# Linear attention: value and output weights folded, one 512-column context product per tile, fill units cut into single matmuls

**Profile.** One profiled execution on the slowest core, in us unless ns is written; L12 is line 12 of the kernel. 1 busy time (PEld: TensorE's weight loads), 2 busy tenths in 40 slices (PEclk: granted clock), 3 DMA queues, 4 the chain that ended last, 5 costly groups with the idle time before them and its releaser, 6 DMA issues. The chain is left out here.

```text
span 4012.2 us, 53332 instructions
## 1 busy us (share of the span) xinstructions
PE 3845.0 (96%) x20072; PEld 2236.0 (56%) x20072; DVE 2496.0 (62%) x4200; ACT 1413.2 (35%) x2537; POOL 771.1 (19%) x734
## 2 busy tenths in 40 slices
PE   8999999999999899999999999899999999999998
PEld 3444445554466577775677764455555555555564
DVE  0889965552257555557758558877767565655563
ACT  2988845552233211111114424211111133333232
POOL 1111111221101444436220101122112110000000
PEclk9999999999999999999999989999999999999999
DMA  5111121101110433311010022100010011111110
GB/s 194 53 40 53 50 75 35 32 30 61 42 38 23 177 136 105 123 41 77 1 71 1 1 109 63 62 22 22 21 43 22 16 55 37 37 37 38 42 37 24
DMA packets 133975, 215.54 MB, mean 54 GB/s; under 512 B 42576, under 2 KB 95056, under 8 KB 123104
## 3 DMA queue, kind: packets, MB, share of 16 engines
q1 hardware_dynamic: 133728, 212.19, 15.1%
HBM read 168.12 MB, written 44.04 MB: 53 GB/s over the span
## 5 line engine op out<-in xcount | busy, mean ns | idle before, releaser
L1345 PE MATMUL l3a_po<-l3a_wo,l3a_cT 128*128 128x512 f32 x512 | 229.5, 596 | 1.2 <-ACT l3a_cT L1546 1.2
L1345 PEld LDWEIGHTS l3a_po<-l3a_wo,l3a_cT 128*128 128x128 f32 x512 | 95.6, 190 | 119.9 <-issue 115.5
L851 DVE TENSOR_TENSOR x<-x,l1x_po 128x512 f32<-128x512 f32 (+1 forms) x154 | 88.3, 581 | 86.7 <-PE l1x_po L642 86.0
L1126 POOL TENSOR_TENSOR l3x_ws<-l3x_wq 128x256 f32<-128x256 f32 x16 | 13.5, 841 | 579.2 <-DMA l3x_wo<-in_L_xattn_Wo 378.6
L2849 POOL TENSOR_TENSOR l0x_q<-l0x_q,l0x_qi 128x512 f32<-128x512 f32 x64 | 65.4, 1044 | 298.3 <-DVE l0x_qi L3138 298.3
L1229 PE MATMUL l3x_pj<-kvT,l3x_ws 128*128 128x512 f32 x256 | 120.4, 602 | 2.3 <-DVE l3x_qT L1676 2.2
L1229 PE MATMUL l3a_pj<-kvT,l3a_ws 128*128 128x512 f32 x256 | 120.7, 605 | 1.6 <-DVE l3a_raw L1676 0.8
L1345 PE MATMUL l3x_po<-l3x_wo,l3x_cT 128*128 128x512 f32 x256 | 115.3, 593 | 0.7 <-ACT l3x_cT L1546 0.7
L1345 PE MATMUL l3x_pc<-l3x_wo,l3x_cT 128*128 128x512 f32 x256 | 115.2, 593 | 0.0
L2388 DVE TENSOR_SCALAR_CACHE_REDUCE l0a_keep<-l0a_keep,l0a_scalars 128x1376 uint16<-128x1376 uint16 x64 | 105.4, 1646 | 3.6 <-DVE l0a_scalars L2394 1.5
L1643 DVE TENSOR_TENSOR l3a_part<-l3a_raw,l3a_sinq 64x512 f32<-64x512 f32 x128 | 102.2, 799 | 4.0
(11 more groups left out here) (667 smaller groups left out, 9221.0 us busy)
## 6 DMA issues: line engine op xcount, KB each, us to landing
l1x_kb<-l1x_keys SPq DMA_DIRECT2D x32, 512.0 KB, 4.7
l1x_vb<-l1x_values SPq DMA_DIRECT2D x32, 512.0 KB, 3.4
l1x_keys<-l0a_kv SPq DMA_DIRECT2D x40, 256.0 KB, 2.0
fill_wk<-in_L_xattn_Wk SPq DMA_DIRECT2D x8, 1024.0 KB, 6.1
kvT<-in_L_xattn_Wv SPq DMA_DIRECT2D x8, 1024.0 KB, 5.6
l1x_values<-l0a_kv SPq DMA_DIRECT2D x32, 256.0 KB, 2.3
l1x_wq<-in_L_xattn_Wq SPq DMA_DIRECT2D x8, 1024.0 KB, 5.1
l1x_sbias<-in_L_xattn_bias SPq DMA_DIRECT2D x8, 1024.0 KB, 7.2
```

The lines of the kernel that those rows point to most:

```text
L851: nc.vector.tensor_tensor(dst, dst, src, ALU.add).then_inc(added, 1)
L1345: mm = pe.matmul(outs[t % 2][:, :], cT[:, h, t * P:(t + 1) * P], wo[:, u, h, :], start=h == 0, stop=h == GH - 1)
```

**Starting point.**

| what | value |
|---|---|
| timed, median of 3 runs | 4020.15 us (4013.19 to 4022.35) |
| profiled execution, span | 4012.2 us |
| TensorE busy over the span | 3845.0 us (96%) |
| VectorE / ScalarE / GpSimd busy | 2496.0 (62%) / 1413.2 (35%) / 771.1 us (19%) |
| mean granted TensorE clock | 0.989 |

**Computes.**

```python
q = einsum('oc,bcn->bon', Wq, x)                 # 512 x 512 per sample: 8 heads of 64 rows
kv = einsum('oc,bcn->bon', Wkv, context)
k, v = split(kv, 2, axis=1)
q = softmax(split_heads(q), axis=-2) * scale     # over the 64 rows of a head
k = softmax(split_heads(k), axis=-1)             # over the 512 positions
v = split_heads(v)
ctx = einsum('bhdn,bhen->bhde', k, v)
out = einsum('bhde,bhdn->bhen', ctx, q)
out = einsum('oc,bcn->bon', Wout, out.reshape(b, h * e, n)) + b_out[None, :, None]
mean, var = out.mean(axis=1), out.var(axis=1)    # over the 64 output channels
return (out - mean) * rsqrt(var + 1e-05) * g
```

**Patch.** Keys are multiplied by the context itself instead of by projected values: one product of 512 columns a tile, on the transposed context that another layer's fill already keeps in memory. The value weights and the output weights are multiplied once, ahead of the tiles, and the folded 64 x 64 matrix of each head is applied to that product in sixteen 64 x 64 matmuls. The value projection, its copy by ScalarE, the block-diagonal buffer and the lead-in's placeholder matmuls are gone. Keys and queries now have one bank pair each, without taking turns. The three fill units of a tile are split into pieces of one or two of their four steps, placed between transposes; one piece stands between the folded product and its application. VectorE's order moves with it.

```diff
-BEFORE, WITHIN = KC + 1, {(0, 1): 0, (2, 1): 1, (3, 1): 2}
+BEFORE, WITHIN, LAID = KC + 1, 3, (((0, 0, 1), (0, 1, 3)), ((0, 3, 4), (1, 0, 2)), ((1, 2, 3), (1, 3, 4)), ((2, 0, 1), (2, 1, 2)))
...
-        wv = st.sb("wv", [P, XHID])
+        wv = st.sb("wv", [P, XP, P])
+        w2 = st.sb("w2", [P, 2, XP, S])
...
-        v = st.sb("v", [P, 2, 2, KC, XHID])
...
-        cd = st.sb("cd", [P, 2, XP, P])
+        gT = st.sb("gT", [P, XHID])
...
-        pc = st.ps("pc", [P, 2, 2, P])
+        pc = st.ps("pc", [P, XHID])
...
-                        sp.wait_ge(v_ready, KC * n + KC + 1)
+                        sp.wait_ge(k_ready, KC * n + KC + 1)
...
                         pe.wait_ge(cx_loaded[u], 8 * (n + 2 - u))
                     if begun(n, c):
-                        pe.wait_ge(q_shifted, KC * n + c + 1)
+                        pe.wait_ge(k_exped, 8 * n + 2 * c + 1)
                     for b in range(2):
-                        mm = pe.matmul(pj[:, c % 2, b, :], wk[rows(b), c * P:(c + 1) * P], cx[rows(b), u, :],
+                        mm = pe.matmul(pj[:, 0, b, :], wk[rows(b), c * P:(c + 1) * P], cx[rows(b), u, :],
                                   start=True, stop=True)
                     mm.then_inc(k_ready, 1)
 
...
                     if c == 0:
                         pe.wait_ge(f.normed, n + 2)
                     if begun(n, c):
-                        pe.wait_ge(v_copied, KC * n + c + 1)
+                        pe.wait_ge(q_shifted, KC * n + c + 1)
                     for b in range(2):
-                        mm = pe.matmul(pj[:, (c + 1) % 2, b, :], f.xn[rows(b), c * P:(c + 1) * P], wq[rows(b), :],
+                        mm = pe.matmul(pj[:, 1, b, :], f.xn[rows(b), c * P:(c + 1) * P], wq[rows(b), :],
                                   start=True, stop=True)
                     mm.then_inc(q_ready, 1)
 
-                def values(n, u, c):
-                    pe.wait_ge(k_exped, 8 * n + 2 * c + 3)
-                    for b in range(2):
-                        mm = pe.matmul(pj[:, c % 2, b, :], cx[rows(b), u, c * P:(c + 1) * P], wv[rows(b), :],
-                                  start=True, stop=True)
-                    mm.then_inc(v_ready, 1)
+                def folded_weights():
+
+                    for h in range(XH):
+                        r = h % 2
+                        bank = pm if r else pc
+                        mm = pe.matmul(bank[:, (h // 2) * S:(h // 2 + 1) * S], wv[rows(r), h // 2, :], wo[rows(r), h // 2, :],
+                                       start=True, stop=True)
+                    mm.then_inc(w2_ready, 1)
 
                 def turn(n, u, c, i):
                     b = i % 2
...
                         mm = pe.transpose(f.pt[:, j * P:(j + 1) * P], src[:, j * P:(j + 1) * P], m.ident[:, :])
                     mm.then_inc(turned, 1)
 
-                def context(n, u, c):
-
-                    pe.wait_ge(turn_copied, 16 * n + 4 * c + 3)
-                    if c == 0:
-                        pe.wait_ge(v_copied, KC * n + KC + 1)
-                    if c % 2 == 0:
-                        pe.wait_ge(c_copied, 2 * n + c // 2 + 1)
-                    for b in range(2):
-                        for j in range(KC):
-                            mm = pe.matmul(pc[:, b, c % 2, :], v[:, u, b, j, c * P:(c + 1) * P], kT[:, b, j, c * P:(c + 1) * P],
+                def context(n):
+
+                    pe.wait_ge(turn_copied, 16 * n + 4 * KC - 1)
+                    if n == 0:
+                        pe.wait_ge(w2_copied, 3)
+                    for j in range(KC):
+                        for b in range(2):
+                            mm = pe.matmul(pc[rows(b), :], m.kvT[:, j, 0, n * P + b * S:n * P + (b + 1) * S], kT[:, b, j, :],
                                            start=j == 0, stop=j == KC - 1)
-                    if c % 2:
-                        mm.then_inc(c_ready, 1)
+                    mm.then_inc(c_ready, 1)
 
                 def projected(n):
 
-                    pe.wait_ge(c_copied, 2 * n + 3)
+                    pe.wait_ge(c_copied, n + 2)
                     pe.wait_ge(yr_ready, n + 1)
-                    for b in range(2):
-                        for h in range(XP):
-                            mm = pe.matmul(pm[:, (b * XP + h) * S:(b * XP + h + 1) * S], cd[:, b, h, :], wo[:, h, :],
-                                           start=True, stop=True)
+                    for h in range(XH):
+                        for b in range(2):
+                            bank = pc if b else pm
+                            mm = pe.matmul(bank[rows(h % 2), (h // 2) * S:(h // 2 + 1) * S], gT[rows(b), h * S:(h + 1) * S],
+                                           w2[rows(b), h % 2, h // 2, :], start=True, stop=True)
                     mm.then_inc(m_ready, 1)
 
                 def attend(n):
...
                     pe.wait_ge(ysq_ready, n + 2)
                     pe.matmul(pm[:, :], mean[:, :], ysq[:, :], start=True, stop=True).then_inc(var_ready, 1)
 
-                def filled(n, c, r):
-                    if (c, r) in WITHIN:
-                        fill.unit(pe, within(n) + WITHIN[c, r])
+                def filled(n, i, lo, hi):
+                    fill.unit(pe, within(n) + i, lo, hi)
 
                 def body(n, u):
                     for c in range(KC):
...
                         turn(n, u, c, 1)
                         if c == 0 and not first(n):
                             means(n - 1)
-                        filled(n, c, 0)
+                        filled(n, *LAID[c][0])
+                        turn(n, u, c, 2)
                         if not last(n):
                             queries(n + 1, 1 - u, c)
-                        turn(n, u, c, 2)
-                        context(n, u, c)
                         if c == 1 and not first(n):
                             variances(n - 1)
+                        if c == KC - 1:
+                            context(n)
                         turn(n, u, c, 3)
-                        if not last(n):
-                            values(n + 1, 1 - u, c)
-                        if c == KC - 1:
-                            projected(n)
-                        filled(n, c, 1)
+                        filled(n, *LAID[c][1])
+                    filled(n, 2, 2, 3)
+                    projected(n)
+                    filled(n, 2, 3, 4)
                     attend(n)
 
                 fill.unit(pe, HELD)
                 fill.unit(pe, HELD + 1)
                 pe.wait_ge(loaded, 96)
+                folded_weights()
                 for c in range(KC):
                     keys(0, 0, c)
                     queries(0, 0, c)
-                    spin(pe, m, f.pt, 8)
-                    values(0, 0, c)
                     if c < BEFORE - 2:
                         fill.unit(pe, HELD + 2 + c)
                 over(pe, body)
...
-
-                def value(n, u, c):
-                    act.wait_ge(v_ready, KC * n + c + 2)
-                    nc.scalar.copy(v[:, u, :, c, :], pj[:, c % 2, :, :]).then_inc(v_copied, 1)
 
                 def turn(n, c, i):
                     act.wait_ge(turned, 16 * n + 4 * c + i + 2)
...
                             roots(n - 1)
                         turn(n, c, 3)
                         if not last(n):
-                            value(n + 1, 1 - u, c)
                             exp_query(n + 1, 1 - u, c)
 
                 nc.scalar.preload_act_table_set("natural_log_exp_and_others")
...
                 for c in range(KC):
                     for b in range(2):
                         exp_key(0, c, b)
-                    value(0, 0, c)
                     exp_query(0, 0, c)
+                act.wait_ge(w2_ready, 2)
+                for r, bank in enumerate((pc, pm)):
+                    nc.scalar.copy(w2[:, r].rearrange("p h s -> p (h s)"), bank[:, 0:XP * S]).then_inc(w2_copied, 1)
                 act.wait_ge(loaded, 96)
                 over(act, body)
                 biased(T - 1)
...
                 f.late_shifts(dve)
                 fill.copy(dve, HELD + 1)
-                def diagonal(n, half):
-
-                    dve.wait_ge(c_ready, 2 * n + half + 2)
-                    if half == 0 and not first(n):
-                        dve.wait_ge(m_ready, n + 1)
-                    cols = slice(2 * half, 2 * half + 2)
-                    nc.vector.tensor_copy(cd[0:S, :, cols, 0:S], pc[0:S, :, :, 0:S])
-                    nc.vector.tensor_copy(cd[S:P, :, cols, S:P], pc[S:P, :, :, S:P]).then_inc(c_copied, 1)
-
-                def filled(n, c, r):
-                    if (c, r) in WITHIN:
-                        fill.copy(dve, within(n) + WITHIN[c, r])
+                def contexts(n):
+
+                    dve.wait_ge(c_ready, n + 2)
+                    nc.vector.tensor_copy(gT[:, :], pc[:, :]).then_inc(c_copied, 1)
+
+                def mixers(n):
+
+                    dve.wait_ge(m_ready, n + 2)
```

(49 more changed lines are left out.)

**Predicted.** The prediction took TensorE to set the layer's pace, busy 44.78 of a tile's 46.00 us. Seven tiles at 4.7 us (33 us), last tile 3 and lead-in 8 sum to 44 us: 4020 becomes 3976 us, between 3955 and 3998.

**Effect.** Change in run time: -1.6%.

The changed kernel takes 3951.47 us (median of 4 runs, 3950.97 to 3956.74) against 4016.73 us before, measured together: 65.3 us less, a ratio of 0.9838 with a 95% interval of 0.9824 to 0.9852. The forecast was 3976 us, with a range from 3955 to 3998: right in direction, but the time lies 3.5 us under the range. (The sum started from 4020 us; beside the changed kernel the one before took 3.4 us less than that.) The profiled executions differ by 4012.2 - 3949.6 = 62.6 us.

A forecast was written before the change was run, and what follows sets the result against it.

The forecast's parts named there:

- the new output product: Sixteen 64 x 64 products added to each tile, estimated at 2.5 us from the old output product's sixteen records at 2.0 us.
- the forecast's sum: 33 us from seven tiles, 3 us from the last tile and 8 us from the lead-in: 44 us less.
- What was removed: Per tile, four values-by-keys products, four value projections and the old output product leave TensorE, together 13.3 us.
- the forecast 7.2: TensorE's net loss of work per tile, about 7.2 us, after adding the context product and sixteen small products.
- The new waits: Waits newly appearing in each tile, together taken as 2.5 us, leaving 4.7 us a tile of gain.
- the predicted wait for the fill bank: Second chunk: VectorE empties the fill unit's one bank only behind query maximum and subtraction; 1.5 to 2 us of waiting.
- behind its roots as forecast: ScalarE's roots delay a transpose in the tile, with no context product to hide them; no separate size given.
- The forecast wait of 0.4 us between folded product and application: Only one fill piece is left there in place of a unit, some 0.4 us short.
- The opposite case: Single key and query banks and fixed order make the transpose chain cost about 8 us a tile; near 4030 us; slower 0.02.
- The last tile: The layer's final tile, already held by waits, gives 3 us.
- The lead-in and the first tile: Lead-in loses placeholders and value projections, then VectorE limits it: 8 us with folding; each of seven tiles gives 4.7 us.
- The placeholder matmuls, counted at 2.05 us each: Four blocks in the lead-in, 2.05 us each, counted as time the lead-in loses.

**Why the time fell below the forecast range.**

**Main cause of the result.** TensorE sets the pace in the changed layer, and folding value and output weights took 9.1 us of matmuls out of a tile, of 46.5 us that it was busy in a tile of 47.7 us (the forecast read a stretch of 46 us as a tile). Of the 62.6 us between the two profiled executions 56.5 us lie in that layer. With ten matmuls (8.8 us) whose product nothing reads put into seven of the eight tiles of the changed kernel, the layer went from 383.7 back to 435.2 us, against 440.3 us before, and the kernel to 4003.9 us: the time followed TensorE's work, and a tile took 48.8 us, so the new order alone shortens none. Cutting the fill units (matmuls of a later layer, woven in) into pieces is the smaller part: with the fold kept and the units whole, 43 of the layer's 56.5 us remain.

**The step that failed: the new output product was estimated at 2.5 us a tile and takes 0.62.** The estimate took the price of the old product's sixteen records (2.0 us) over to sixteen smaller matmuls. The trace shows 32 records in 0.62 us, four starting within 0.02 us. Issued so that neighbours share a quarter of the array (and a bank), the same products take 1.47 us, and a tile 0.83 us more. So two things were missed: 64 x 64 products are cheap in themselves (1.47 us, not 2.5), and neighbours in different quarters run together (0.62). The Trainium skill's page "TensorEngine Tiling (Array Packing)", section "Key Properties", says that different tiles of the array can execute weight loads and matmuls in parallel; the trace agrees, with 1.47 / 0.62 = 2.4 times between the two orders. The term is 1.9 us a tile, 13 us over the seven tiles that the forecast's sum multiplies. With it, that sum would have been 44 + 13 = 57 us and the forecast 3963 us, inside the stated range and 12 us from the measured time instead of 25; most of the rest lies in the last tile and outside the layer.

**What was removed: right.** Four context products at 1.78, four value projections at 1.06 and the old output product at 1.9 us, 13.3 us a tile, are gone by their starts, and the new context product costs 3.59 us where 3.6 was expected. The net is 13.3 - 3.59 - 0.62 = 9.1 us instead of the forecast 7.2.

**The new waits: right in place and nearly in size.** 2.5 us a tile was forecast to be lost; 9.1 - 6.15 = 2.95 us was. Of that, 1.94 us is idle time of TensorE, and most of it the predicted wait for the fill bank, 1.69 us a tile: with VectorE's copy moved ahead of the query work the kernel takes 3939.0 us, 12.4 us less. The other 1.0 us is no wait: TensorE's busy time fell by 8.1 us a tile, not by 9.1, partly because the cut value units take longer (a tile with three of them is busy 39.37 us, one with three key units 37.68). ScalarE adds some, up to 0.79 us before one transpose, behind its roots as forecast. The forecast wait of 0.4 us between folded product and application did not show: the application to the queries starts at 705.90, right behind the fill piece. The opposite case, that single banks and the fixed order would cost 8 us a tile, did not come about; nor would it have given its 4030 us, as 8 - 7.2 = 0.8 us a tile is 6 us, less than the 8 us from the lead-in.

**The last tile: too low.** 3 us was forecast because waits already held it; it gave 6.3 us. Work was removed there too, 4.8 us (it has no value projections to lose), and the fill pieces stand where transposes would wait for ScalarE, 0.68 us each. With the units whole again in the changed kernel the last tile takes 38.3 us, against 33.4 with pieces and 39.65 before: without pieces only 1.3 us comes back, and most of the removed work turns into such waits.

**The lead-in and the first tile: two misses that cancelled, by luck.** Together they gave 12.0 us against 12.7 forecast (8 and 4.7). But up to the first transpose the lead-in, with the folding, went from 31.8 to 19.3 us, 12.5 us less; and the first tile, from there to its application, took 44.4 us against 44.0 and gave nothing. The placeholder matmuls, counted at 2.05 us each, cost nothing: they stood in a wait for ScalarE's exponentials, and without them alone the old lead-in grows from 31.8 to 36.0 us, since TensorE waits and its granted clock falls. By the rows, what shortens the changed lead-in is that the value projections, which waited for those exponentials, are gone: a chunk goes from 9.0 to 5.5 us. Nor does VectorE limit it, as forecast: from 560 to 580 us TensorE is busy 20.00 of 20.00 us, VectorE 17.25. The first tile loses its share in waits of up to 2.6 us and at a granted clock of 0.86 from 580 to 604 us.

**Outside the layer: not forecast.** In the two profiles a later layer took 255.5 us before and 247.5 us after (from its first transpose to the same projection of the next layer), with the granted clock at 0.63 and 0.60 in its first two stretches of 20 us before, and 0.91 and 0.83 after. In the kernel before without its placeholders the same layer took 244.1 us, so the shorter time there does not need the fold; what sets it is open. These 8.0 us are more than the 3.5 us by which the range was missed, so that the time fell outside it may in part be chance. Runs of the kernel before in one comparison spread from 4004.1 us of span at a mean clock of 0.992 to 4019.9 at 0.987.

**What to carry to other kernels.**

Where a tile's rows show one engine busy for 97% of it, most of the work taken off that engine comes back as time: here 6.15 of 9.1 us a tile. The first thing to look for is the wait that then appears at a single bank: one copy moved in VectorE's order was worth 12 us more, and with it 7.7 of the 9.1 us came back. Don't price small matmuls by the record of larger ones; look for a row in which neighbours lie in different quarters of the array, and order them so. Before counting filler matmuls as saved time, read what ended the idle time behind them.

**What the runs showed of the hardware that was not expected.**

Sixteen float32 products of 64 x 64 by 64 columns take 0.62 us when they alternate between the four quarters of the array (and between two banks), and 1.47 us quarter by quarter.

Short waits cost more here than their length. With the placeholder matmuls left out of the kernel before, TensorE waits 2.15 to 2.39 us in each chunk of the lead-in, 9.0 to 10.4 us long: the granted clock from 575 to 593 us was 0.82, a mix of its two levels of 2.4 and 1.2 GHz, and one fill unit took 4.60 us instead of 3.65; with placeholder matmuls in the waits it stayed at 1.00. The Trainium skill's page "TensorE: Matmul & The Clock Gate", section "What's actually happening", says that the throttled state is the default and activity releases it, and the lead-in agrees. The changed kernel, which has no placeholders either, loses clock in its first tile, where three waits last 2.3 to 2.6 us: 0.86 from 580 to 604 us.

Splitting the fill units cost more where their matmuls use half the array's columns: in the changed kernel a tile with three value units (64 output rows a matmul) takes 42.26 us and one with three key units 41.02; with whole units, before, the same two tiles took 47.84 and 47.69 us. The value pieces take 1.01, 1.87 and 1.01 us, 3.9 us a unit, against 3.5 us whole; a key unit takes 3.4 us in pieces and 3.5 whole.
